# New order in the written-out lists of all engines and of the queue; phi is loaded behind the first turned attention

## The diff under test

The set of operations is the same. All written-out lists (the queue of SyncE, GpSimd, ScalarE, VectorE, TensorE) have a new order up to step 31, and so has the tail of TensorE and, by one item, that of ScalarE; the loop is as before. The queue's work is put into functions, with the load of phi behind `turn_attn(0)` and that of the last group of x behind `place_values()`. The halves of one turn (`turn_x1`, `turn_xn2`, `turn_own_high`, `turn_own_low`) are now items of their own; `load_experts(0)` and `(1)` wait for the last mix and the last cuts. `y_bias` also waits for the `y_low` of the chunk before. Before, the two turns of a group stood one behind the other in the queue, high then low, after `turn_attn(0)` to `(5)` those of `xn2`, then `turn_attn(6)`, `(7)`, then groups 2 to 7 in order.

```diff
...
+            load_first(0); load_first(1); load_first(2); load_first(3); load_context(); load_x(1); load_wqv()
+            load_x(2); load_x(3); load_x(4); load_x(5); load_x(6); place_context(); turn_attn(0); load_phi()
+            turn_attn(1); place_values(); load_x(7); turn_attn(2); turn_attn(3); turn_attn(4); turn_attn(5)
+            turn_xn2(0); turn_attn(6); turn_xn2(1); turn_attn(7); turn_x1(2, 0); turn_x1(2, 1); turn_x1(4, 0)
+            turn_x1(3, 0); turn_x1(3, 1); turn_x1(4, 1); turn_x1(6, 0); turn_x1(6, 1); turn_x1(5, 0); turn_x1(5, 1)
+            turn_x1(7, 0); turn_x1(7, 1); load_experts(0); load_experts(1); turn_own_low(0); turn_own_high(0)
+            turn_own_high(1); turn_own_high(2); turn_own_low(1); turn_own_low(2); turn_own_high(3); load_experts(2)
+            load_experts(3); turn_own_low(3); load_experts(4); load_experts(5); load_experts(6); load_experts(7)
+            store(0); store(1); store(2); store(3)
...
-            root(0, 0); root(0, 1); root(0, 2); root(0, 3); root(0, 4); root(0, 5); sum_x(0); root(0, 6); root(0, 7)
-            gated_low(0); sum_x(1); phi_low(0); phi_low(1); gated_low(1); sum_x(2); root(1, 0); phi_low(2)
-            gated_low(2); phi_low(3); sum_x(3); root(1, 1); gated_low(3); sum_x(4); root(1, 2); gated_low(4); sum_x(5)
-            less(2); root(1, 3); gated_low(5); sum_x(6); less(3); gated_low(6); root(1, 4); sum_x(7); less(4)
-            root(1, 5); gated_low(7); less(5); root(1, 6); less(6); root(1, 7); less(7); sums(0); own_low(0)
...
+            root(0, 0); root(0, 1); root(0, 2); root(0, 3); root(0, 4); sum_x(0); root(0, 5); root(0, 6); gated_low(0)
+            sum_x(1); phi_low(0); phi_low(1); gated_low(1); sum_x(2); root(0, 7); phi_low(2); gated_low(2); sum_x(3)
+            root(1, 0); phi_low(3); gated_low(3); sum_x(4); root(1, 1); gated_low(4); root(1, 2); sum_x(5); less(2)
+            gated_low(5); sum_x(6); root(1, 3); root(1, 4); gated_low(6); sum_x(7); less(3); gated_low(7); less(4)
+            root(1, 5); root(1, 6); less(5); less(6); root(1, 7); own_low(0); less(7); sums(0); totals(0); sums(1)
...
-            norm_x1(3); wx_high(3); attn_high(7); gated_high(6); x1_high(2); norm_x1(4); x1_high(3); gated_high(7)
-            norm_x1(5); xn2_high(1); x1_high(4); x1_high(5); norm_x1(6); x1_high(6); norm_x1(7); own_exps(0)
-            x1_high(7); own_high(0, 0); own_high(0, 1); caps(0); exps(0); caps(1); exps(1); own_exps(1); logs(1)
...
+            attn_high(7); row_exp(3); x1_high(2); gated_high(6); wx_high(3); norm_x1(3); norm_x1(4); gated_high(7)
+            x1_high(3); x1_high(4); norm_x1(5); norm_x1(6); x1_high(5); x1_high(6); own_exps(0); own_high(0, 0)
+            own_high(0, 1); norm_x1(7); caps(0); exps(0); x1_high(7); caps(1); exps(1); own_exps(1); logs(1); logs(2)
...
-            logs(64); weights(64); weights_high(64); weights(65); weights_high(65); slots_copy(68); y_high(70)
+            logs(64); weights(64); weights(65); weights_high(64); weights_high(65); slots_copy(68); y_high(70)
...
+                    wait(dve, y_lo, c)
...
-            stats_x(0); wsim_copy(); stats_x(1); sim_weights(); x_low(0, 1); x_low(0, 0); context_row(); stats_x(2)
-            sim_most(0); stats_x(3); stats_x(4); attn_divide(0); x_low(1, 0); x_low(1, 1); attn_low(0); stats_x(5)
-            x_low(2, 0); sim_most(1); x_low(2, 1); context_low(); batch_top_local(0); stats_x(6); row_cut(0)
...
-            attn_divide(7); gate_weights(3); gate(6, 0); gate(6, 1); attn_low(7); add_x1(4, 1); stats_x1(4); wx_low(3)
-            x1_low(2); add_x1(5, 0); add_x1(5, 1); stats_x1(5); gate(7, 1); gate(7, 0); x1_low(3); own_copy(0, 0)
-            add_x1(6, 1); add_x1(6, 0); own_copy(0, 1); stats_x1(6); x1_low(4); x1_low(5); add_x1(7, 0); add_x1(7, 1)
-            stats_x1(7); own_copy(0, 2); own_copy(0, 3); x1_low(6); own_copy(1, 0); xn2_low(1); own_copy(1, 1)
-            own_copy(1, 2); own_copy(1, 3); x1_low(7); most(0); cuts(0); own_low(0); most(1); cuts(1); most(2)
...
+            stats_x(0); wsim_copy(); stats_x(1); context_row(); sim_weights(); x_low(0, 1); x_low(0, 0); context_low()
+            sim_most(0); stats_x(2); attn_divide(0); stats_x(3); attn_low(0); x_low(1, 1); x_low(1, 0); stats_x(4)
+            stats_x(5); sim_most(1); batch_top_local(0); x_low(2, 1); x_low(2, 0); row_cut(0); attn_divide(1)
...
+            stats_x1(4); bar(3); gate_weights(3); gate(6, 1); gate(6, 0); x1_low(2); wx_low(3); add_x1(5, 0)
+            add_x1(5, 1); own_copy(0, 0); gate(7, 0); gate(7, 1); stats_x1(5); add_x1(6, 0); add_x1(6, 1); stats_x1(6)
+            x1_low(3); own_copy(0, 1); add_x1(7, 0); x1_low(4); add_x1(7, 1); stats_x1(7); own_copy(0, 2)
+            own_copy(0, 3); x1_low(5); x1_low(6); own_copy(1, 0); own_copy(1, 1); xn2_low(1); own_low(0)
+            own_copy(1, 2); own_copy(1, 3); most(0); cuts(0); most(1); cuts(1); x1_low(7); most(2); cuts(2)
...
-            warm(0); warm(1); turn_wsim(); warm(2); turn_context(); warm(3); warm(4); warm(5); turn_x(0, 1)
-            turn_x(0, 0); context_row(); warm(6); warm(7); turn_x(1, 0); similarity(0); turn_x(1, 1); values()
-            turn_x(2, 0); turn_x(2, 1); similarity(1); warm(8); warm(9); warm(10); turn_x(3, 0); spread_top(0)
-            turn_x(3, 1); warm(11); batch_row(0); similarity(2); turn_x(4, 0); warm(12); turn_x(4, 1); warm(13)
...
-            own_logits(0, 2); own_logits(0, 3); own_logits(1, 0); own_logits(1, 1); own_logits(1, 2); own_logits(1, 3)
-            differences_of(0); differences_of(1); own_logits(2, 0); differences_of(2); differences_of(3)
-            differences_of(4); own_logits(2, 1); differences_of(5); own_logits(2, 2); differences_of(6); slots_of(5)
-            own_logits(2, 3); own_logits(3, 0); differences_of(7); differences_of(8); slots_of(6); differences_of(9)
...
+            warm(0); warm(1); turn_wsim(); warm(2); warm(3); warm(4); warm(5); warm(6); turn_context(); warm(7)
+            warm(8); context_row(); warm(9); warm(10); warm(11); warm(12); turn_x(0, 0); turn_x(0, 1); warm(13)
+            warm(14); similarity(0); turn_x(1, 0); turn_x(1, 1); values(); turn_x(2, 0); turn_x(2, 1); similarity(1)
+            warm(15); spread_top(0); turn_x(3, 1); hat(0, 0); turn_x(3, 0); similarity(2); batch_row(0); hat(0, 1)
+            turn_row(0); turn_x(4, 1); hat(1, 0); hat(1, 1); turn_x(4, 0); similarity(3); turn_x(5, 1); spread_top(1)
...
+            own_logits(0, 3); own_logits(1, 0); own_logits(1, 1); own_logits(1, 2); own_logits(1, 3); differences_of(0)
+            differences_of(1); own_logits(2, 0); differences_of(2); differences_of(3); own_logits(2, 1)
+            differences_of(4); differences_of(5); slots_of(5); differences_of(6); differences_of(7); slots_of(6)
+            differences_of(8); differences_of(9); own_logits(2, 2); own_logits(2, 3); slots_of(7); differences_of(10)
...
-            mix_outs(64); slots_of(64); mix_outs(65); mix_outs(66); mix_outs(68); mix_outs(72); mix_outs(73)
-            mix_outs(74); slots_of(65); slots_of(66); slots_of(67); slots_of(68); mix_outs(76); experts_of(69)
+            mix_outs(64); mix_outs(65); mix_outs(66); mix_outs(68); mix_outs(72); slots_of(64); slots_of(65)
+            slots_of(66); mix_outs(73); slots_of(67); slots_of(68); mix_outs(74); mix_outs(76); experts_of(69)
...
```

More of the change, by code:

```diff
@@ L370, in _, with load_x, load_first, load_context @@
         def _(sp):
-            for g in range(G):
+            def load_x(g):
                 b, t0 = divmod(g * GT, MT)
[L373 to L380, removed]
+                sp.dma_start(xres_b[:, b, t0:t0 + GT], x_tiles[:, b, t0:t0 + GT]).then_inc(x_in[g], 16)
+            def load_first(i):
+                sp.dma_start(xres_b[:, 0, i:i + 1], x_tiles[:, 0, i:i + 1]).then_inc(x_first[i], 16)
+            def load_context():
+                sp.dma_start(hq, ctx_rows.rearrange("b j d -> j b d")).then_inc(hq_in, 16)
+            def load_wqv():
+                sp.dma_start(wqv, w_qv.rearrange("(k p) e -> p k e", p=P)).then_inc(wqv_in, 16)
+            def load_phi():
+                sp.dma_start(phi32, phi_rows).then_inc(phi_in, 16)
             def turn_attn(g):
@@ L386, in turn_attn @@
                                        attn_rows[:, g % 2]).then_inc(at_in[g], 16)
[L388 to L409, removed]
@@ L411, in _, with place_context, place_values @@
-            for k in range(2):
-                sp.wait_ge(mix_done[k], G)
-            def turn_own(t):
+            def place_context():
+                sp.wait_ge(hq_lo, 1)
+                sp.dma_start(hqh[J:P, 0], hq_low[0:J_1]).then_inc(hq_placed, 16)
+                sp.dma_start(hqh[0:J_2, 1], hq_low[J_1:J]).then_inc(hq_placed, 16)
+                sp.dma_start(hqh[J_2:J_2 + J, 1], hqh[0:J, 0]).then_inc(hq_placed, 16)
+            def place_values():
+                sp.wait_ge(hw_lo, 2)
+                sp.dma_start(hwh[J:P, 0], hw_low[0:J_1]).then_inc(hw_placed, 16)
```

(84 more changed lines are left out.)

96 lines of the change are left out of this document (39 added, 57 removed).

## The computation

```python
def xattn(enc, dec, w_sim, b_sim, W_qv, b_qv):
    w1, w2, w3 = w_sim[:d], w_sim[d:2*d], w_sim[2*d:]
    Sim = (enc @ w1)[:, :, None] + (dec @ w2)[:, None, :] + einsum('bid,bjd->bij', enc * w3, dec) + b_sim[0]
    hq_hat = einsum('bij,bjd->bid', softmax(Sim, 2), dec)
    hc_bar = einsum('bi,bid->bd', softmax(max(Sim, 2), 1), enc)[:, None, :]
    return concatenate([enc, hq_hat, enc * hq_hat, enc * hc_bar], -1) @ W_qv + b_qv

def ffn(x, phi, W, b):
    logits = einsum('bmd,dnp->bmnp', x, phi)
    dispatch = softmax(logits, axis=0)                      # over the batches
    combine = softmax(logits over all n, p)
    slots = einsum('bmd,bmnp->bnpd', x, dispatch)
    y = einsum('bnpd,nde->bnpe', slots, W) + b[None, :, None, :]
    return einsum('bnpd,bmnp->bmd', y, combine)

x = x + xattn(layernorm(x), ctx, ...)
x = x + ffn(layernorm(x), phi, W, b)
```

## Baseline

| | before |
|---|---|
| time, median of 3 runs | 367.33 us |
| span of the profiled execution, slowest core | 379.6 us |
| PE busy | 353.0 us (93%) |
| VectorE (DVE) busy | 290.5 us (77%) |
| GpSimd (POOL) busy | 274.6 us (72%) |
| ScalarE (ACT) busy | 269.4 us (71%) |
| moved by DMA | 38.21 MB |

### Its profile

How to read it: one execution, slowest core, us unless ns; L and a number is a source line. 1 busy time by engine, 2 the same in 40 slices (tenths; PEclk the granted TensorE clock), 3 DMA queues, 4 the chain that set the end, 5 groups by cost and what they waited for, 6 DMA issues and landing times.

```text
span 379.6 us, 8646 instructions; the slowest of 8 cores (374.4 to 379.6 us)
## 1 busy us (share of the span) xinstructions
PE 353.0 (93%) x3109; PEld 277.1 (73%) x3109; DVE 290.5 (77%) x522; ACT 269.4 (71%) x603; POOL 274.6 (72%) x299
## 2 busy tenths in 40 slices
PE   4888799989898899998899998999999999999996
PEld 3757588877667377675777787788788788788785
DVE  2799968897995888888799987888668668657713
ACT  2668886865356579786889777888768768768740
POOL 3255499869697748787899868897777777777750
PEclk9989999999998998899998889989889889889899
DMA  7995311211245369965704362070070080080001
GB/s 176 239 301 162 85 30 28 58 31 28 56 85 103 64 135 277 245 123 111 112 3 150 101 206 45 16 235 3 16 236 2 6 245 2 8 244 2 2 0 57
DMA packets 65845, 38.21 MB, mean 101 GB/s; under 512 B 40860, under 2 KB 65239, under 8 KB 65547
## 3 DMA queue, kind: packets, MB, share of 16 engines
q1 hardware_dynamic: 65785, 37.65, 39.9%
q10 hardware_dynamic: 18, 0.00, 0.0%
HBM read 26.53 MB, written 0.52 MB: 71 GB/s over the span
## 4 chain that ended last, share of the span: by engine, by line
PE 62%; DVE 14%; issue 7%; POOL 5%; ACT 5%; DMA 4%; SPq 1%; DVEq 0%; ACTq 0%; POOLq 0%
PE log_ps L1206 28%; PE slot_ps L1223 10%; PE out_ps L1254 6%; DMA r_x<-in_x 4%; PE misc_ps L1240 4%; DVE small L800 2%; PE slot_ps L1166 2%; PE slot_ps L1170 2%; PE out_ps L1186 2%; DVE r_at L968 2%; PE misc_ps L1166 1%; PE misc_ps L1170 1%; POOL r_diff L481 1%; PE out_ps L1103 1%; SPq L375 1%
## 5 line engine op out<-in xcount | busy, mean ns | idle before, releaser
L1206 PE MATMUL log_ps<-r_phi,r_x 128*128 128x256 f16 x1152 | 147.6, 289 | 6.1 <-DVE r_at L968 6.0
L1206 PEld LDWEIGHTS log_ps<-r_phi,r_x 128*128 128x128 f16 x1152 | 118.2, 103 | 29.7 <-issue 10.1
L519 POOL TENSOR_TENSOR r_gate<-r_at 128x512 f32<-128x512 f32 x64 | 84.3, 1321 | 25.1 <-ACT r_at L701 24.8
L952 DVE TENSOR_REDUCE r_attn<-log_ps 128x256 f32<-128x768 f32 x64 | 61.0, 954 | 30.7 <-PE log_ps L1206 29.8
L968 DVE SCALAR_TENSOR_TENSOR r_at<-r_attn,log_ps 128x768 f32<-128x768 f32 x64 | 60.6, 950 | 2.3 <-POOL r_gate L519 1.1
L533 POOL TENSOR_TENSOR r_diff<-r_cut,r_diff 128x256 f16<-128x256 f32 x64 | 46.1, 724 | 19.5 <-ACT r_diff L723 19.2
L701 ACT ACTIVATE r_at<-r_at 128x768 f32<-128x768 f32 x64 | 53.3, 832 | 5.6 <-DVE r_at L968 4.4
L1223 PE MATMUL slot_ps<-r_diff,r_own 128*128 128x256 f16 x384 | 53.8, 289 | 0.0
L527 POOL TENSOR_TENSOR r_ctx<-r_gate 128x256 f32<-128x256 f32 x64 | 48.4, 760 | 6.7 <-DVE r_ctx L960 6.2
L960 DVE SCALAR_TENSOR_TENSOR r_ctx<-r_at,r_ctx 128x256 f32<-128x256 f32 x64 | 44.6, 697 | 10.6 <-ACT r_ctx L715 10.2
L1223 PEld LDWEIGHTS slot_ps<-r_diff,r_own 128*128 128x128 f16 x384 | 39.3, 103 | 8.2 <-issue 1.3
(11 more groups left out here) (147 smaller groups left out, 611.1 us busy)
## 6 DMA issues: line engine op xcount, KB each, us to landing
r_w<-in_L_ffn_W SPq DMA_DIRECT2D x8, 2048.0 KB, 10.2
r_x<-in_x SPq DMA_DIRECT2D x7, 512.0 KB, 13.6
r_own<-in_L_ffn_phi SPq DMA_DIRECT2D x1, 2048.0 KB, 15.1
r_diff<-in_L_ffn_b SPq DMA_DIRECT2D x32, 64.0 KB, 6.9
r_w<-in_L_xattn_W_qv SPq DMA_DIRECT2D x1, 1024.0 KB, 9.8
r_x<-in_x SPq DMA_DIRECT2D x4, 128.0 KB, 3.3
out<-r_x SPq DMA_DIRECT2D x4, 128.0 KB, 1.8
r_w<-in_ctx SPq DMA_DIRECT2D x1, 308.0 KB
```

The source lines that it names most:

```text
L519: pool.tensor_tensor(pair_sum[:, s % 2], e[:, 0:2], e[:, 2:4], ALU.add).then_inc(pair_ready, 1)
L952: dve.tensor_reduce(top[:, s % 2], diffs_ps[s % 2].rearrange("p b n -> p n b"), AX.X, ALU.max).then_inc(diff_top, 1)
L1206: last = pe.matmul(diffs_ps[s % 2][:, b - 1], dxt[:, g, xs, t, h], phh[:, ws, h, c * CW:c * CW + CW], start=(n == 0 and h == 0), stop=(n = ...
```

## On the chip

The edit saved 4.3% of the run time.

The kernel takes 351.47 us after the change (median of 4 runs, 349.84 to 351.88) against 367.33 us before (same chip); the ratio is 0.9568, with a 95% interval of 0.9533 to 0.9604. What that profile shows behind 142 us is not compared with the profile after.

The account below looks back on a forecast made before the run. The prediction held the core bound by a chain through the small engines to about 140 us, then by TensorE. Gains of 1.3 + 2.8 + 1.2 = 5.3 us, less about a third, gave 363.8 us, range 357.5 to 370.

Parts of the forecast that it names:

- only waits of an engine behind an item that came too early can be won: Whole kernel: no operation is taken out, so only waits behind items too early in an engine's own list can be won.
- the sum is 5.3 us: Gains at the start, the last mix and the first `most`: 1.3 + 2.8 + 1.2 = 5.3 us, before a deduction.
- 1.3 at the start: Start: `x_low(1, *)` behind the statistics pass of group 3 alone, no longer also group 4; a pass took 1.30 us.
- 2.8 at the last mix: Last mix: ready some 2.8 us earlier, as GpSimd has done one root less before `gated_low(7)`.
- 1.2 at the first `most`: First `most` on VectorE: now ahead of `x1_low(7)`, which took 1.23 us on the chain.
- TensorE full there: After about 140 us: the core is held by TensorE, no longer by a chain through the small engines.
- `less(3)` would move in ahead of `gated_low(7)`: GpSimd before the last mix: `less(3)` moves in at about the same 2.37 us as the postponed `less(4)`.
- a third is to be taken off: About a third off the 5.3 us, for GpSimd's postponed `less` and roots behind the last mix and for clock.
- idle time that is filled is paid for in clock: TensorE once full: filled idle time partly paid in clock, granted 0.81 from 150 to 160 us, 1.00 from 170 to 180.
- the load of phi, at its new place, should cost little: Queue: moving phi's load costs little, since its first reader stood late enough in ScalarE's list.
- if the last group reached TensorE late at step 4: Step 4: turned last group 6 us late and early gain only 2 us give about 371 us; chance of slower 0.27.

Follow-up runs that it names:

- old lists: The kernel before with only one extra wait added, that of y_bias for y_low of the chunk before, all lists unchanged: 367.4 us, ratio 0.9993.

## Afterwards

### Why the prediction was wrong

The main cause of the 16 us is that both stages ahead of the loop, the front (all up to the first `most`) and steps 0 to 31, were rid of waits behind items placed too early, not one of them only: with old lists the first `most` came at 134.4 us and steps 0 to 31 took 109.2 us; after the change it is 126.1 us and 101.4 us (medians of the cores), while step 32 to the end went from 115.9 to 116.4 us. The prediction had the direction and the front's mechanism, and left out the second stage.

- It said: only waits of an engine behind an item that came too early can be won. That held. Each engine has as many instructions as before (TensorE 3109, VectorE 522, ScalarE 603, GpSimd 299), and in steps 0 to 31 TensorE's waits for `cuts` fell from 9.6 us (12 times) to 2.0 us (3 times).
- It said: the sum is 5.3 us, all of it in the front (1.3 at the start, 2.8 at the last mix, 1.2 at the first `most`). This is the step that failed. The front was mis-sized: measured were 2.4 us up to the first `add_x1`, 4.7 us from there to the last, and 1.2 us from there to the first `most`, 8.3 us together (core by core the last two are 4.1 and 1.8 us). And the term of steps 0 to 31 was missing: 7.8 us. With the steps' new order alone (old front) the kernel took 361.0 us against 367.4 with old lists, and the stage 102.6 us, so 6.6 us of this half are not the front's doing. TensorE's waits for `cuts` in this stage could be read in the trace of before too, 6.0 us on its slowest core (`PE log_ps L1206 <- DVE r_at L968: 6.0, 8, 1.8`). The prediction calls TensorE full there and gives the stage no term.
- It said: GpSimd's `less(4)` and a root ahead of `gated_low(7)` cost the last mix 2.8 us. The mechanism was right: with these two put back the kernel took 355.9 us against 351.5, and 3.4 us more from the first `add_x1` to the first `most`. The working was not: it takes off 2.4 us because `less(3)` would move in ahead of `gated_low(7)`, but `less(3)` stood ahead of it in the old list too, only further up. GpSimd was rid of both items, 2.37 and 2.79 us: `gated_low(7)` ended 63.5 us behind the first `add_x1` with old lists and 57.8 us after the change (core 0). Of that a slack of 1.7 us between `gated_low(7)` and the last mix (core 0) is not won, since after the change TensorE and not GpSimd holds that mix.
- It said: the first `most` ahead of `x1_low(7)` is worth 1.2 us. Against the old lists that was the measured 1.2 us, but the item does more: `less(7)` now stands behind `own_low(0)` on GpSimd, and with `x1_high(7)` and `x1_low(7)` put back ahead of the first step, the first `most` came 4.8 us later behind the last `add_x1` (16.8 in place of 12.0 us), 356.3 us in one run. The same wait stands in the new front with the old steps behind it, where these two items were ahead as well: its last `add_x1` came at 116.0 us and not 121.2, its first `most` at 132.8 us and not 134.4, and with 2.2 us more in the old steps it took 366.0 and 367.2 us, next to no gain.
- It said: a third is to be taken off, since the `less` and roots postponed on GpSimd come back, and since idle time that is filled is paid for in clock. Neither showed: TensorE's waits in steps 0 to 31 are 2.7 us in all, and the 0.81 in the trace of before belonged to that execution. In other profiles of old lists and of new ones the clock stayed near 1.00 (busy 10.00 of 10 us at 1.00 from 170 to 180 us after the change), and the loop took the same time to 0.5 us.
- It said: the load of phi, at its new place, should cost little. That is so in the kernel as changed: phi landed at 32.5 us and its first reader on ScalarE started at 39.5 us (core 0). But the place matters. With phi and the last x put back ahead, all else new, the kernel took 358.9 us, 7.5 us more, because `hat(0, 0)`, now ahead of `similarity(2)`, waited for a turned attention that was issued at 25.2 us and took 13.23 us behind phi and that x; with old lists it was issued at 32.4 us, when phi had landed. With phi alone moved under the old lists the kernel took 375.7 us, 9 us more than before; phi was issued only at 34.4 us and the placed values came behind it. The place is no gain of its own; the new front needs it, and the old one does not.
- It said: if the last group reached TensorE late at step 4, the change would cost time (371 us). This did not come, by the same 2.7 us.

What stays open: which items of the steps' new order give the 7.8 us. With the core's own items back at their old places in the new softmax order the stage took 113.9 us, with them at the new places in the old softmax order 117.9 us on one core (at a clock of 0.90 to 1.00, which made TensorE's own work 3 us longer); both are longer than the old 109.2 us, so neither half has a gain of its own. Nor was it tried what of the 2.4 us at the start comes from VectorE's list and what from the queue, and this size itself is known to some 1 us only. Phi and the last x were put back together, so the 7.5 us are not shared out between these two loads either.

### What to carry to other kernels

Where every engine works through a fixed list, add up, stage by stage, all waits of the engine that seems full, also the short ones (12 times up to 1.8 us were 9.6 us here), before calling a stage bound by its work. An order is worth what its parts are worth together: here the whole gained 16 us, the front alone about 1 us or nothing (366.0 and 367.2 us), the steps alone 6 us (361.0 us), and the moved load alone lost 9 us (375.7 us), so a list moved by itself is no test of the whole. Before a clock from one profile is put into a sum, look whether the profiled execution took as long as the timed ones.

### What the runs showed of the hardware

A transpose on the queue that took 3.1 us in the median of eight (at most 3.7) took 13.23 us behind a load of 2 MB on the same queue, and landed 1.6 us behind it. And the old lists ran with a granted clock of 0.928 as a mean of the slowest core in one execution (span 379.6 us) and, with one wait added that costs nothing, 0.986 in another (365.4 us), so the order of work alone did not set the reduced clock of the first.
